# Moving one diagonal block of an attention kernel from the tail into the seventh group of rows

**Profile.** The page is one execution under the profiler, slowest core; times in us unless marked ns, Lnnn a source line. Parts: engine busy times, 40 slices in busy tenths (PEclk is TensorE's granted clock), DMA queues, the critical chain, the costliest instruction groups (busy, mean ns, idle before and its releaser), DMA issues.

```text
span 413.6 us, 6688 instructions; the slowest of 8 cores (405.4 to 413.6 us)
## 1 busy us (share of the span) xinstructions
PE 390.7 (94%) x2098; PEld 190.8 (46%) x2098; DVE 342.6 (83%) x589; ACT 279.3 (68%) x634; POOL 107.9 (26%) x158
## 2 busy tenths in 40 slices
PE   5988999999999999999999999999999999999790
PEld 0234445444445545455554455444444456555450
DVE  3969976788988989999999999998998954687536
ACT  3996687786877787686877777886568753276100
POOL 2845621221221313131313131342222112121000
PEclk9999999999999999999999999999999999999867
DMA  8995952344353444444444444499769865468505
GB/s 208 249 116 97 151 98 48 56 76 78 59 89 57 79 74 69 86 75 78 72 81 78 77 78 77 83 176 171 137 123 151 149 109 103 78 106 164 164 0 203
DMA packets 59605, 43.70 MB, mean 106 GB/s; under 512 B 44913, under 2 KB 45233, under 8 KB 59570
## 3 DMA queue, kind: packets, MB, share of 16 engines
q0 software_dynamic: 13392, 24.39, 35.2%
q1 hardware_dynamic: 46178, 18.89, 23.0%
HBM read 6.43 MB, written 2.10 MB: 21 GB/s over the span
## 4 chain that ended last, share of the span: by engine, by line
PE 66%; DVE 12%; ACT 9%; issue 7%; DMA 5%; ACTq 0%; SPq 0%; DVEq 0%; POOLq 0%
PE ps L1186 31%; PE ps L1211 24%; PE ps L1228 6%; DVE cacc L955 3%; DMA zsum<-e_ring 3%; DVE weight L975 3%; ACT e_ring L776 2%; DMA store<-xt 2%; DVE t_ring L918 2%; PE ps L1192 2%; ACT keep L661 1%; ACT eh_ring L771 1%; ACT store L732 1%; DVE el_ring L926 1%; DVE store L1114 1%
## 5 line engine op out<-in xcount | busy, mean ns | idle before, releaser
L622 POOL DMA_DIRECT2D zsum<-e_ring x93 | 81.1, 875 | 249.3 <-ACT e_ring L776 245.6
L1186 PE MATMUL ps<-xh 128*128 128x512 f16 (+3 forms) x288 | 104.7, 364 | 2.6 <-ACT store L732 1.5
L732 ACT ACTIVATE store<-ps,nbias 128x512 f32<-128x512 f32 x128 | 86.5, 678 | 30.0 <-DVE weight L975 28.9
L1186 PE MATMUL ps<-xh,xl 128*128 128x512 f16 (+3 forms) x288 | 104.7, 364 | 0.0
L1186 PE MATMUL ps<-xl,xh 128*128 128x512 f16 (+3 forms) x288 | 104.7, 364 | 0.0
L918 DVE SCALAR_TENSOR_TENSOR t_ring<-ps,shift 128x512 f32<-128x512 f32 x104 | 71.4, 687 | 40.0 <-PE ps L1186 30.8
L771 ACT ACTIVATE eh_ring<-t_ring 128x512 f16<-128x512 f32 x104 | 65.4, 629 | 57.0 <-DVE t_ring L918 46.5
L975 DVE SCALAR_TENSOR_TENSOR weight<-store,rz_row,weight 128x512 f32<-128x512 f32 x120 | 89.6, 746 | 1.1
L1211 PE MATMUL ps<-eh_ring,xTh 128*128 128x512 f16 x208 | 80.1, 385 | 0.5 <-DVE el_ring L926 0.4
L1211 PE MATMUL ps<-eh_ring,xTl 128*128 128x512 f16 x208 | 80.3, 386 | 0.0
L1211 PE MATMUL ps<-el_ring,xTh 128*128 128x512 f16 x208 | 80.3, 386 | 0.0
(11 more groups left out here) (126 smaller groups left out, 339.6 us busy)
## 6 DMA issues: line engine op xcount, KB each, us to landing
zsum<-e_ring POOLq DMA_DIRECT2D x93, 256.0 KB, 3.5
store<-xt SPq DMA_DIRECT2D x8, 512.0 KB, 9.6
store<-xq SPq DMA_DIRECT2D x4, 512.0 KB, 8.9
out<-store SPq DMA_DIRECT2D x7, 256.0 KB, 2.1
keep<-keep SPq DMA_TRANSPOSE x24, 3.8
out<-store SPq DMA_DIRECT2D x2, 128.0 KB, 1.9
xh<-xTh SPq DMA_TRANSPOSE x8, 3.4
xl<-xTl SPq DMA_TRANSPOSE x6, 3.8
```

The lines of the kernel that those rows point to most:

```text
L622: nc.gpsimd.dma_start(zsum[:, z_copy[v], cols(tile.blk)], e_ring[:, v % E_SLOTS, :], accum_op=ALU.add).then_inc(z_added[v % E_SLOTS], 16)
L732: nc.scalar.activation(store[:, tile.o % EXP_SLOTS, :], ps[:, tile.bank, :], ACT.Exp, bias=nbias[:, n:n + 1], scale=float(2.0 ** (-2 * XS) ...
L1186: last = nc.tensor.matmul(wide(ps[:, slot, new:]), a[:, tile.row, k, :], channels(c, k, tile.blk * TPB + len(kept), TPB - len(kept)), star ...
```

**Timings so far.**

| what | value |
| --- | --- |
| time, median of 3 runs | 412.64 us (412.59 to 413.79) |
| the profiled execution, own time | 415.75 us |
| its span, slowest core (core 0) | 413.6 us |
| spans of cores 1 to 7 | 405.8, 411.5, 405.4, 406.3, 408.8, 409.0, 409.3 us |
| mean granted clock of core 0, core 3 | 0.980, 0.990 |
| busy, PE / DVE / ACT / POOL | 390.7 (94%) / 342.6 (83%) / 279.3 (68%) / 107.9 us (26%) |
| DVE, subtraction of a tile (L918), mean of 104 | 687 ns |
| DVE, low part of a tile (L926), mean of 96 | 717 ns |

**Reference program.**

```python
mu = jnp.mean(x, axis=1, keepdims=True); var = jnp.var(x, axis=1, keepdims=True)
x_norm = (x - mu) * jax.lax.rsqrt(var + EPS)
x_flat = x_norm.reshape(B, C, H * W)                      # 4 x 256 x 4096
correlation = jnp.einsum('bcn,bcm->bnm', x_flat, x_flat)
attn = jax.nn.softmax(correlation, axis=-1)
context = jnp.einsum('bcm,bnm->bcn', x_flat, attn).reshape(B, C, H, W)
s = jnp.mean(context + x, axis=(2, 3))
cw = jax.nn.sigmoid(jax.nn.relu(s @ w1.T + b1) @ w2.T + b2)
out = x + gamma * (context * cw[:, :, None, None])
```

**Patch.** Diagonal block 2 leaves the tail. Its four tiles are taken in the seventh group of other rows, one ahead of each of the two tiles of block 5 and of the two of block 2. The sixth pair follows the fifth directly, and block 3's diagonal follows it. The number of last tiles whose denominators are summed by TensorE from the rings rather than through `zsum` goes from 3 to 4. The steps of the sums at the end are set anew.

```diff
-LATE = (2, 3)
+SPARE = 2
+SPARE_AT = ((6, 5), (6, 2))
+LAST = 3
...
+            amid = (g, blk) in SPARE_AT
             for t in range(GROUP):
+                if amid:
+                    u = SPARE_AT.index((g, blk)) * GROUP + t
+                    add("direct", SPARE * TPB + u, SPARE, u, True, u == 0, u == TPB - 1)
...
+            if (g, blk) == SPARE_AT[1]:
+                accs.append(SPARE)
...
-        if p == len(pairs) - 1:
-            for t in range(TPB):
-                add("direct", LATE[0] * TPB + t, LATE[0], t, True, t == 0, t == TPB - 1)
-            accs.append(LATE[0])
...
-    OWN0 = TILES - 3 * TPB
+    OWN0 = TILES - 2 * TPB
...
-    PAIR_AT = [PAIR0] + [PAIR0 + (p + 1) * TPB for p in range(1, PAIRS)] + [OWN0 + TPB]
-    AFTER = PAIR_AT[1:PAIRS - 1] + [OWN0, OWN0 + 2 * TPB]
+    PAIR_AT = [PAIR0] + [PAIR0 + (p + 1) * TPB for p in range(1, PAIRS + 1)]
...
-    Z_LATE = 3
+    Z_LATE = 4
...
-        s_mem = [keep[:, u * TPB:(u + 1) * TPB, :].rearrange("p s n -> p (s n)") for u in range(2)]
+        s_late = keep[:, TPB:2 * TPB, :].rearrange("p s n -> p (s n)")
+        s_spare = [keep[:, 12:14, :].rearrange("p s n -> p (s n)"), keep[:, 6, :], keep[:, 7, :]]
...
-        SUMMED = [0, 0, 9]
-        WHOLE = [0, 2, 9, 11]
-        GATHERED = [4, 6, 11]
-        OWNED = [4, 6, 11]
-        SPREAD = [5, 7, 12]
-        NORMALISED = [5, 7, 12]
+        SUMMED = [0, 0, 5]
+        WHOLE = [0, 2, 5, 6]
+        GATHERED = [3, 6, 8]
+        OWNED = [3, 6, 8]
+        SPREAD = [4, 7, 9]
+        NORMALISED = [4, 7, 9]
...
-                if tile.blk == LATE[1] and tile.t == 0:
-                    act.wait_ge(fold_low, FOLDS)
...
-                w = tile.o if tile is not None and tile.o is not None else k - PAIR0 + OTHERS
+                w = k - PAIR0 + OTHERS if k >= PAIR0 else -1 if tile.o is None else tile.o
```

More of the change, by code:

```diff
@@ L97, in tile_order @@
                 unit.update({(g * GROUP + t, pair): slot for pair, slot in kept})
-                add("other", QT + g * GROUP + t, blk, t, blk < QB, t == 0, t == GROUP - 1, kept=tuple(kept), taken=taken)
+                add("other", QT + g * GROUP + t, blk, t, blk < QB, t == 0, t == GROUP - 1, kept=tuple(kept), taken=taken,
+                    acc=int(amid))
+            if (g, blk) == SPARE_AT[1]:
+                accs.append(SPARE)
             if blk < QB:
@@ L131, in tile_order @@
     for t in range(TPB):
-        add("direct", LATE[1] * TPB + t, LATE[1], t, True, t == 0, t == TPB - 1)
-    accs.append(LATE[1])
+        add("direct", LAST * TPB + t, LAST, t, True, t == 0, t == TPB - 1)
+    accs.append(LAST)
     return tiles, accs, flips, pairs
@@ L158, in attention_gate_kernel @@
     GROUPS = OTHERS // PER_GROUP
-    OWN0 = TILES - 3 * TPB
+    OWN0 = TILES - 2 * TPB
+    GROUP_AT = [tile.k for tile in others if tile.o % PER_GROUP == 0]
     SIDE0 = OWN0 - TPB
@@ L170, in attention_gate_kernel @@
     turns = [[p for p in range(PAIRS) if pairs[p][0] == i] for i in range(QB)]
-    PAIR_AT = [PAIR0] + [PAIR0 + (p + 1) * TPB for p in range(1, PAIRS)] + [OWN0 + TPB]
-    AFTER = PAIR_AT[1:PAIRS - 1] + [OWN0, OWN0 + 2 * TPB]
-    assert PAIR_AT[PAIRS - 2] == SIDE0 and PAIR_AT[PAIRS - 1] == OWN0 and len(AFTER) == PAIRS
+    PAIR_AT = [PAIR0] + [PAIR0 + (p + 1) * TPB for p in range(1, PAIRS + 1)]
+    assert PAIR_AT[PAIRS - 2] == SIDE0 and PAIR_AT[PAIRS - 1] == OWN0
     ZF = sum(1 for own in turns if own)
@@ L198, in attention_gate_kernel @@
         else:
-            at_step.setdefault(AFTER[tile.pair] + tile.t // 2, []).append(tile)
+            at_step.setdefault(PAIR_AT[tile.pair + 1] + tile.t // 2, []).append(tile)
     for tile in flips:
-        at_step.setdefault(AFTER[tile.pair] + (TPB + tile.t) // 2, []).append(tile)
+        at_step.setdefault(PAIR_AT[tile.pair + 1] + (TPB + tile.t) // 2, []).append(tile)
     assert [c.cx for k in sorted(at_step) for c in at_step[k]] == list(range(len(by_v) + len(flips)))
@@ L484, in copies_by, with mirrored @@
             return copied[tile.k + 1]
[L486 to L492, removed]
+        def mirrored(blk, t):
+            if blk == SPARE:
+                return s_spare[t][:, 0:(TPB - 1 - t) * P]
+            at = t * (TPB - 1) - t * (t - 1) // 2
+            return (s_early if blk in EARLY else s_late)[:, at * P:(at + TPB - 1 - t) * P]
         def cols(blk):
@@ L740, in keep_scores @@
                 act.wait_ge(sub_done, tile.v + 1)
-                if tile.blk == LATE[1] and tile.t == 0:
-                    act.wait_ge(fold_low, FOLDS)
                 if tile.t < TPB - 1:
                     later = slice((tile.t + 1) * P, BLK)
-                    to = mirrored(tile)[:, mirror_at(tile.t) * P:mirror_at(tile.t + 1) * P]
-                    nc.scalar.copy(to, ps[:, tile.bank, later]).then_inc(copy_done, 1)
+                    nc.scalar.copy(mirrored(tile.blk, tile.t), ps[:, tile.bank, later]).then_inc(copy_done, 1)
             def fold_exps(tile):
@@ L1175, in scores @@
                     kept = [keep[:, unit, tile.t * P:(tile.t + 1) * P] for _, unit in tile.taken]
-                    copies = copied[tile.k - tile.o % PER_GROUP]
+                    copies = copied[GROUP_AT[tile.o // PER_GROUP]]
                 else:
-                    at = [mirror_at(u) + tile.t - u - 1 for u in range(tile.t if tile.pair is None else 0)]
-                    kept = [mirrored(tile)[:, a * P:(a + 1) * P] for a in at]
+                    kept = [mirrored(tile.blk, u)[:, (tile.t - u - 1) * P:(tile.t - u) * P]
+                            for u in range(tile.t if tile.pair is None else 0)]
                     copies = copied[tile.k]
```

**Effect.** The kernel now needs 1.2% less time.

| kernel | median | runs, lowest to highest | ratio to the kernel before (95% interval) |
| --- | --- | --- | --- |
| before | 413.22 us | 4 runs, 412.59 to 414.44 us | |
| changed | 409.43 us | 4 runs, 409.06 to 409.88 us | 0.988 (0.9837 to 0.9924) |

The change makes the kernel 1.2% faster, 3.8 us between the medians. The profiled execution took 409.29 us against 415.75 us.

What follows compares the result with a forecast made beforehand. The prediction took TensorE to bound the kernel nearly everywhere. With the end stall gone and block 2's move about neutral, it took 4.5 us off the unprofiled 412.64 us, giving 408.1 us, range 405.3 to 411.8 us.

Steps and rivals of the forecast that it cites:

- The late transfer holds VectorE and through it TensorE, and goes with the change: End of core 0: last sum lands 10.86 us after issue, TensorE waits 2.75 us behind VectorE; the wait should vanish.
- It is late because of the loads that follow the last turned tiles: End of core 0: the last needed transfer is now issued about 10 us ahead, before those 2 MB of loads.
- The slow clock goes with the gap: Core 0, 393 to 404 us: granted clock 0.65, 512-column matmuls 0.63 instead of 0.38 us; most of this should vanish.
- Moving block 2 is about neutral: Block 2's tiles: some 9 us leave the tail, and group seven's stretch grows by 8 to 10 us.
- A new wait of some 0.3 us before block 2's sums are spread: Where only one context lies between gathering and spreading block 2's sums, a wait of some 0.3 us may come.
- Each diagonal tile waits for the copy of the one before, some 2 us in all: Group seven, behind saturated VectorE: 2 us for three tiles, last sums still late, about 414.5 us; slower given 0.09.
- The sum: Core 0 falls to 405.5 to 406.5 us, about 7 us in the profile; 4.5 us taken off the unprofiled time.

Runs made afterwards that it cites:

- the rings alone: Kernel before with the last four tiles' denominators, instead of three, summed from the rings, block 2 left in the tail: 410.70 us; beside the changed kernel 410.46 us.
- the move alone: Changed kernel with block 3's first tile again summed through `zsum` and its total three steps behind that tile's scores: 412.71 us, ratio 0.9965.

**Why the prediction was right, and where a term was off.**

The main cause of the measured outcome is one late transfer. In the kernel before, the last addition of exponentials into `zsum` was issued while 2 MB of input loads were moving; on core 0 it took 10.86 us to land. VectorE, which works in order, waited 3.3 us for it, and the reciprocal that TensorE needed next stood behind it, so TensorE idled 2.75 us. The shortest proof is one line: letting TensorE sum the last four tiles from the rings (the buffers that hold their exponentials) instead of the last three, so that this transfer is not needed, took the kernel from 414.02 to 410.70 us (ratio 0.991, interval 0.9882 to 0.9939) with block 2 left where it was. The move of block 2 added about 1.5 us to that.

The steps, one by one:

- **The late transfer holds VectorE and through it TensorE, and goes with the change.** Right. Before, the transfer took 8.2 to 10.9 us on all eight cores; VectorE waited 0.7 to 3.3 us for it, and TensorE's gap went from none to 2.75 us. So core 3, which the prediction took as free of this, had the late transfer too, but no gap of TensorE. After the change no wait for it is left on any core. Moving block 2 while keeping that transfer left the time at 412.71 us against 414.02 (ratio 0.9965, 0.9927 to 1.0003), with a transfer of 11.45 us and a gap of 2.43 us on one core.
- **It is late because of the loads that follow the last turned tiles.** The prediction only said that the needed transfer would now go ahead of these loads; that they are the reason was shown afterwards. With nothing changed but these loads held until the sums were whole, the kernel took 410.5 us against 414.02, and the same addition, at the same place in GpSimd's order, landed in 3.3 us on every core. The Trainium skill says in "DMA: Bandwidth & Descriptors", section "Issuing engines are not separate DMA queues", that transfers started by the scalar, sync or GpSimd engine end up on the same 16 DMA engines and interleave there. The trace agrees: GpSimd's addition took 10.86 us beside SyncE's loads.
- **The slow clock goes with the gap.** Right on core 0: the granted clock was 0.65 from 393 to 404 us before (0.50, the level of 1.2 GHz, from 391 to 400 us), and after the change it is 1.00 until TensorE's dense work ends. How much each part cost shows in the time from the end of the groups to the end of the span, before the change: 142.2 us on core 3 without a gap, 144.5 us on core 5 with a gap of 2.4 us and a clock that stayed at 1.00 until its matmuls ended, 149.4 us on core 0 with a gap of 2.75 us. So on core 0 about 2.7 us were the gap and about 4.5 us what followed it at the lower clock. The Trainium skill, in "TensorE: Matmul & The Clock Gate", section "Wait — 56ns, not 53.3ns?", gives 426.7 ns from one 512-column matmul to the next at 1.2 GHz and 215.7 ns at 2.4 GHz. The trace agrees with 0.43 us behind the gap (390.88 to 391.31 us) and 0.22 us ahead of it.
- **Moving block 2 is about neutral.** Nearly, and a little better. The prediction let the 9 us that leave the tail come back as 8 to 10 us in the groups, and so put the move at nothing. Measured: the groups grew by 8.0 us (198.9 to 206.9), and the tail shrank by 9.1 us, from a median of 143.05 us with the rings alone to 133.95 with the whole change. In the traces that is 1.1 us won, as much as TensorE's waits for ScalarE's stores in the groups fell (1.5 to 0.4 us); that these waits are what pays for the move is read from the traces, and no run changes them alone. Timed side by side the move is worth 1.5 us (410.46 against 408.96). Averaged over all cores of these runs the spans are 1.2 us apart; the rest lies in how far the slowest core stands above the others.
- **A new wait of some 0.3 us before block 2's sums are spread.** It did not come as a wait: the spreading starts 0.33 us behind the start of the matmul ahead of it, where the matmuls follow each other at 0.22 us, so some 0.1 us.
- **Each diagonal tile waits for the copy of the one before, some 2 us in all.** This was the way to the slower side; it came to 0.2 us, once.
- **The sum.** Core 0 was put at 405.5 to 406.5 us and came to 406.5. But the metric is the slowest of eight, and that was 407.1 us: cores now differ mostly by when their first group of rows ends, 64.6 to 67.0 us, and part of that is how long TensorE waits at the start for the first loads, 4.2 to 6.4 us by core (2.1 of the 2.4 us between the first and the last core). This spread had no term in the sum. The forecast of 408.1 us was 1.3 us too low against 409.43 us: the gain, put at 4.5 us, came to 3.8 us, and the kernel before, put at 412.64 us, to 413.22 us. On a second occasion the gain was 4.35 us (413.31 to 408.96). That 4.5 us came so near is partly luck. It was a guess at what an ordinary run holds of the stall, and stood for the stall alone; without the stall and without the move the kernel won 2.85 to 3.3 us on two occasions, and the move, put at nothing, brought most of the rest.

**What to carry to other kernels.**

When an engine that works in order waits for a small transfer near the end, look at what else is issued in those microseconds: here 2 MB of loads that nobody needed for another 10 us cost some 3.3 us through two engines and a clock, and either holding them or not needing the transfer won it back. A change that moves much and sets a constant beside it should be taken apart: the constant alone brought 2.85 of 4.35 us, timed side by side. Where the same work stands can matter a little: here four tiles cost 9 us in a tail bound by TensorE and 8 us in the groups, where TensorE's waits fell by 1.1 us.

**What the runs showed of the hardware that was not expected.**

Gaps of nearly the same length had very different consequences for the clock. In the one profiled execution of the kernel before, TensorE's gaps of 2.75 us on core 0 and 2.4 us on core 2 were followed by a granted clock of 0.50, the lower of its two levels. It fell about 0.6 us after the matmuls had begun again on core 0 and about 1.3 us after on core 2, and stayed there through some 10 and 7 us of unbroken matmuls before it rose again. Gaps of 2.4 us on core 5 and 2.2 us on core 7 left it at 1.00 until the matmuls ended. The stages of core 0, then of core 5:

```profile
386.00:390.00 4.00, 1.25 (x8) 0.52 (x7) 1.72 (x5) 0.00 (x0) 0.00 (x0) 1.00 0.54 181
391.00:400.00 9.00, 9.00 (x52) 5.33 (x51) 3.44 (x11) 0.59 (x1) 0.00 (x0) 0.50 0.00 0
401.00:404.00 3.00, 2.18 (x17) 1.25 (x15) 2.45 (x5) 0.26 (x1) 0.00 (x0) 1.00 0.00 0
```

```profile
386.00:390.00 4.00, 1.60 (x10) 0.85 (x9) 2.02 (x6) 0.00 (x0) 0.00 (x0) 1.00 0.54 196
391.00:396.00 5.00, 5.00 (x52) 3.40 (x51) 3.01 (x11) 0.59 (x1) 0.00 (x0) 1.00 0.00 0
```

A gap of 2.43 us in the kernel with the move alone left it at 1.00 too:

```profile
381.00:390.00 9.00, 6.52 (x44) 3.90 (x43) 5.61 (x12) 1.15 (x2) 0.00 (x0) 1.00 0.43 142
390.00:398.00 8.00, 6.93 (x67) 4.48 (x66) 5.93 (x18) 0.84 (x2) 0.00 (x0) 1.00 0.00 0
```

What decides between them was not tried. It goes with the spread of the kernel before, 412.07 to 416.94 us on one chip: in all eleven of its runs there above 414.76 us (of 35) the slowest core had a mean granted clock of 0.978 to 0.983. The changed kernel stays within 408.33 to 409.71 us there, and no core of it is below 0.986.
